# A new stage order for all five engine programs and the load queue of a four-block transformer kernel

## What was changed

Only the position numbers given to in_order are new, on all five programs. The stages, their instructions, their engines and their semaphore waits are the same. The core of the diff:

```diff
--- before.py
+++ after.py
@@ -468,19 +468,19 @@
                 sp.dma_start(out[bass.ts(t, P), :], xs[:, t, :]).then_inc(e_out, 16)
 
             in_order(
-                (rows_in, (0, 1, 3)),
-                (keys_in, (2, 6)),
+                (rows_in, (0, 1, 2)),
+                (keys_in, (3, 5)),
                 (early_in, (4,)),
-                (weights_in, (5, 8, 9)),
-                (context_in, (7,)),
-                (head_query, (10, 13, 18, 22)),
-                (head_out, (11, 14, 20, 23)),
+                (weights_in, (6, 7, 8)),
+                (context_in, (9,)),
+                (head_query, (10, 13, 17, 21)),
+                (head_out, (11, 14, 18, 22)),
                 (late_in, (12,)),
                 (halves_in, (15,)),
-                (tables_in, (16,)),
-                (bias_in, (17,)),
-                (rope_swapped, (19,)),
-                (rope_keys, (21,)),
+                (tables_in, (19,)),
+                (bias_in, (16,)),
+                (rope_swapped, (20,)),
+                (rope_keys, (23,)),
                 (expert_weights, (24, 25)),
                 (results, (26, 27, 28, 29)))
             sp.wait_ge(e_out, 16 * TILES)
@@ -705,33 +705,33 @@
...
-                (zero_corners, (0, 11)),
-                (bias_zero, (1,)),
-                (rstd(g, ln1), (2, 3, 5, 6)),
...
-                (a_values, (8, 10, 19, 20)),
...
-                (bias_scale, (15,)),
-                (bias_parts, (16, 18, 22)),
-                (router_weights, (17,)),
-                (rstd(g, ln2), (21, 24, 29, 35)),
...
-                (b2_scale, (25,)),
...
-                (zero_blocks, (30, 31, 40, 49)),
...
-                (b2_parts, (53, 57, 58)),
...
+                (zero_corners, (5, 7)),
+                (bias_zero, (19,)),
+                (rstd(g, ln1), (2, 3, 4, 8)),
...
+                (a_values, (13, 14, 17, 28)),
...
+                (bias_scale, (20,)),
+                (bias_parts, (21, 24, 25)),
+                (router_weights, (66,)),
+                (rstd(g, ln2), (22, 27, 34, 35)),
...
+                (b2_scale, (18,)),
...
+                (zero_blocks, (0, 1, 16, 23)),
...
+                (b2_parts, (26, 29, 50)),
...
@@ -974,52 +974,52 @@
...
-                (normalise(a, ln1, a_qh), (0, 1, 7, 10)),
-                (k_high, (2, 8)),
-                (a_qevac, (3, 6)),
-                (gates, (4,)),
-                (absolute_sum, (5, 15, 16)),
-                (a_nmax, (9, 17, 28, 39)),
-                (a_exps(0), (11, 19, 31, 41)),
-                (a_exps(1), (12, 20, 32, 42)),
-                (a_exps(2), (13, 22, 34, 46)),
-                (a_exps(3), (14, 23, 35, 47)),
-                (a_oevac, (18, 30, 40, 49)),
...
-                (ternary_out, (25, 27, 38)),
...
-                (wb_high, (29, 48, 62, 80)),
...
+                (normalise(a, ln1, a_qh), (0, 1, 4, 10)),
+                (k_high, (2, 5)),
+                (a_qevac, (3, 7)),
+                (gates, (6,)),
+                (absolute_sum, (8, 13, 16)),
+                (a_nmax, (9, 17, 27, 34)),
+                (a_exps(0), (11, 19, 32, 40)),
+                (a_exps(1), (12, 20, 33, 42)),
+                (a_exps(2), (14, 23, 35, 44)),
+                (a_exps(3), (15, 24, 37, 45)),
+                (a_oevac, (18, 29, 41, 49)),
...
+                (ternary_out, (21, 26, 30)),
...
+                (wb_high, (31, 48, 61, 80)),
...
@@ -1483,61 +1483,61 @@
...
-                (keep_warm, (0, 1, 2, 3, 4, 5, 6, 7, 8, 9, 10, 12, 13, 14, 15, 16, 17, 20, 21, 23, 24, 27, 29, 30, 33, 34, 35, 36, 44, 50, 51, 53, 54, 55, 56, 57)),
-                (a_trans, (11, 22, 41, 60)),
-                (a_pass1(0), (18, 28, 52, 73)),
-                (a_pass1(1), (19, 32, 58, 76)),
-                (a_pass1(2), (25, 38, 66, 81)),
-                (a_pass1(3), (26, 40, 70, 85)),
-                (a_maxT, (31, 48, 74, 92)),
-                (a_scores(0), (37, 61, 79, 94)),
-                (a_scores(1), (39, 62, 80, 95)),
-                (a_scores(2), (42, 64, 83, 98)),
-                (a_scores(3), (43, 65, 84, 99)),
-                (a_weighted(0), (45, 71, 88, 100)),
-                (a_weighted(1), (46, 72, 89, 101)),
-                (a_weighted(2), (47, 77, 90, 103)),
-                (a_weighted(3), (49, 78, 91, 104)),
...
-                (u_product, (63, 82, 110, 125)),
...
-                (b_product, (75, 102, 122, 141)),
...
-                (e_trans, (193, 199, 211, 216)),
...
-                (e_spread(0), (210, 221, 233, 240)),
-                (e_spread(1), (212, 222, 234, 243)),
-                (e_spread(2), (215, 229, 239, 245)),
-                (e_outp(0), (223, 232, 241, 246)),
-                (e_outp(1), (226, 235, 242, 247)),
-                (e_outp(2), (227, 236, 244, 248)))
+                (keep_warm, (0, 1, 2, 3, 4, 5, 6, 7, 8, 9, 10, 12, 13, 14, 15, 20, 22, 23, 26, 27, 29, 30, 31, 38, 39, 40, 41, 42, 44, 45, 46, 47, 48, 50, 52, 53)),
+                (a_trans, (11, 17, 34, 67)),
+                (a_pass1(0), (16, 24, 49, 72)),
+                (a_pass1(1), (18, 28, 54, 74)),
+                (a_pass1(2), (19, 35, 61, 80)),
+                (a_pass1(3), (21, 43, 69, 82)),
+                (a_maxT, (25, 51, 71, 84)),
+                (a_scores(0), (32, 60, 78, 92)),
+                (a_scores(1), (33, 62, 79, 94)),
+                (a_scores(2), (36, 64, 86, 97)),
+                (a_scores(3), (37, 65, 88, 98)),
+                (a_weighted(0), (55, 68, 85, 96)),
+                (a_weighted(1), (56, 75, 89, 100)),
+                (a_weighted(2), (57, 76, 90, 101)),
+                (a_weighted(3), (59, 77, 93, 104)),
...
+                (u_product, (66, 87, 109, 124)),
...
+                (b_product, (81, 103, 120, 139)),
...
+                (e_trans, (188, 202, 209, 223)),
...
+                (e_spread(0), (214, 221, 233, 240)),
+                (e_spread(1), (215, 222, 236, 242)),
+                (e_spread(2), (218, 226, 237, 243)),
+                (e_outp(0), (220, 231, 241, 246)),
+                (e_outp(1), (224, 232, 244, 247)),
+                (e_outp(2), (228, 234, 245, 248)))
...
@@ -1870,66 +1870,66 @@
...
-                (init, (0,)),
-                (init_warm, (1,)),
-                (sums1, (2, 5, 11, 12)),
-                (moments1, (3, 6, 15, 16)),
-                (variance1, (4, 7, 18, 21)),
-                (a_qhigh, (8, 10, 25, 31)),
-                (a_qnlow, (9,)),
-                (k_low, (13, 29)),
...
+                (init, (1,)),
+                (init_warm, (0,)),
+                (sums1, (2, 5, 8, 9)),
+                (moments1, (3, 6, 13, 15)),
+                (variance1, (4, 7, 16, 23)),
+                (a_qhigh, (10, 11, 25, 26)),
+                (a_qnlow, (12,)),
+                (k_low, (14, 27)),
...
-                (a_final, (39, 52, 62, 70)),
...
-                (l_zero, (74,)),
...
-                (w1_low, (132, 146)),
...
+                (a_final, (42, 51, 61, 70)),
...
+                (l_zero, (115,)),
...
+                (w1_low, (148, 157)),
...
                 (b2_rows, (158,)),
...
-                (w2_low, (182, 187)),
...
+                (w2_low, (168, 182)),
```

More of the change, by code:

```diff
@@ L731, in _ @@
[L731 to L734, removed]
+                (zero_corners, (5, 7)),
+                (bias_zero, (19,)),
+                (rstd(g, ln1), (2, 3, 4, 8)),
+                (a_qnlow, (6, 9, 10)),
+                (zero_values, (12,)),
+                (a_values, (13, 14, 17, 28)),
+                (a_keys_late, (11, 15)),
+                (bias_scale, (20,)),
@@ new lines, in _ @@
+                (bias_parts, (21, 24, 25)),
+                (router_weights, (66,)),
+                (rstd(g, ln2), (22, 27, 34, 35)),
+                (f_rparts, (30, 32, 37, 38)),
+                (b2_scale, (18,)),
+                (f_xbias, (31, 33, 45, 46)),
+                (zero_blocks, (0, 1, 16, 23)),
+                (f_round, (36, 40, 44, 51)),
+                (l_keys, (42, 39, 43)),
+                (rstd(g, ln3), (41, 47, 53, 54)),
+                (l_values, (49, 48, 52)),
+                (b2_parts, (26, 29, 50)),
@@ L735, in _ @@
+                (l_plow(0), (55, 57, 61, 67)),
+                (l_plow(1), (56, 58, 62, 68)),
+                (l_clow(0), (59, 63, 69, 72)),
+                (l_clow(1), (60, 64, 70, 73)),
+                (rstd(g, ln4), (65, 71, 74, 78)),
+                (e_comb, (75, 76, 81, 85)),
+                (e_low(0), (77, 82, 86, 89)),
                 (e_low(1), (79, 83, 87, 90)),
@@ L999, in _ @@
[L999 to L1019, removed]
@@ new lines, in _ @@
+                (a_exps(2), (14, 23, 35, 44)),
+                (a_exps(3), (15, 24, 37, 45)),
+                (a_oevac, (18, 29, 41, 49)),
+                (u_out, (22, 36, 52, 65)),
+                (v_out, (25, 38, 54, 66)),
+                (ternary_out, (21, 26, 30)),
+                (wa_high, (28, 43, 59, 70)),
```

(186 more changed lines are left out.)

45 lines of the change are left out of this document (removed).

## The program it belongs to

```python
x = x + tanh(g_xattn[0]) * xattn0(layernorm(x), ctx, ctx)      # 32 query heads, 8 key heads of width 8, softmax
x = x + tanh(g_ffn[0])   * bitffn(layernorm(x), gate, val, out) # ternary weights, 8-bit activations, silu(gate) * val
x = x + tanh(g_xattn[1]) * xattn1(layernorm(x), ctx, Wq, w_kc_q, w_kc_kv, W_qr, W_kr, Wo)  # 16 latent heads with rope
x = x + tanh(g_ffn[1])   * moe(layernorm(x), gate_w, w1, b1, w2, b2)  # 8 experts of width 176, top 2

def bit_linear(x, w, b):
    scale_x = 127.0 / clip(max(abs(x), -1), 1e-5)
    x_dq = clip(round(x * scale_x), -128, 127) / scale_x
    gamma_w = clip(mean(abs(w)), 1e-5)
    return x_dq @ (clip(round(w / gamma_w), -1, 1) * gamma_w).T + b
```

## Where the time went without the edit

| | us |
|---|---|
| time, median of 2 runs | 158.88 (158.74 to 159.01) |
| time of the profiled execution | 159.22 |
| its span, slowest core | 157.4 (all cores 154.4 to 157.4) |
| TensorE matmul busy | 143.8 (91%) |
| VectorE busy | 113.9 (72%) |
| ScalarE busy | 113.5 (72%) |
| GpSimd busy | 90.6 (58%) |
| loaded from HBM | 17.00 MB |

### One profiled run, no edit

One profiled execution on the slowest core, in us unless ns is written; L12 is line 12 of the kernel. 1 busy time (PEld: TensorE's weight loads), 2 busy tenths in 40 slices (PEclk: granted clock), 3 DMA queues, 4 the chain that ended last, 5 costly groups with the idle time before them and its releaser, 6 DMA issues.

```text
span 157.4 us, 4446 instructions; the slowest of 8 cores (154.4 to 157.4 us)
## 1 busy us (share of the span) xinstructions
PE 143.8 (91%) x1670; PEld 105.7 (67%) x1670; DVE 113.9 (72%) x274; ACT 113.5 (72%) x218; POOL 90.6 (58%) x167
## 2 busy tenths in 40 slices
PE   2985998998989999999999799999899999999993
PEld 0252545846644575868876567778489999999982
DVE  5696497979849959989885697937967777954341
ACT  3428699998999567866668998777749989546520
POOL 6417341684175786775455547686547486486660
PEclk9999599999999999999999999999999999999999
DMA  3999999994068993000283600000000000010000
GB/s 79 193 284 341 297 209 350 209 406 168 6 168 227 299 255 123 4 0 2 46 325 89 282 0 4 4 0 4 2 4 0 0 6 4 0 37 2 33 33 33
DMA packets 6948, 17.83 MB, mean 113 GB/s; under 512 B 2000, under 2 KB 3536, under 8 KB 6160
## 3 DMA queue, kind: packets, MB, share of 16 engines
q1 hardware_dynamic: 6928, 17.56, 38.4%
HBM read 17.00 MB, written 0.52 MB: 111 GB/s over the span
## 4 chain that ended last, share of the span: by engine, by line
PE 59%; DMA 12%; DVE 8%; ACT 8%; SPq 6%; issue 4%; POOL 2%; DVEq 0%; POOLq 0%
PE bank L1435 9%; PE bank L1480 8%; DMA arena<-in_w 6%; DMA arena<-in_Wo 6%; PE bank L1263 6%; PE bank L1376 5%; PE bank L1068 4%; PE bank L1311 3%; PE bank L1360 3%; SPq L453 3%; PE bank L1205 2%; PE bank L1232 2%; ACT wgv L754 2%; PE bank L1036 2%; PE bank L1457 1%
## 5 line engine op out<-in xcount | busy, mean ns | idle before, releaser
L213 POOL TENSOR_TENSOR arena<-arena,half 128x1 f32<-128x1 f32 x16 | 10.7, 671 | 14.5 <-DVE arena L202 14.5
L1435 PE MATMUL bank<-arena,w1T 128*128 128x128 f16 x264 | 16.3, 219 | 0.0
L1480 PE MATMUL bank<-w2T,arena 128*128 128x256 f16 x132 | 15.7, 272 | 0.1
L1036 PE MATMUL bank<-wA 128*128 128x512 f16 x36 | 12.9, 493 | 3.1 <-DVE wA L1546 3.1
L688 POOL TENSOR_TENSOR arena<-arena 128x512 f16<-128x512 f32 (+1 forms) x12 | 12.6, 1058 | 5.3 <-ACT arena L973 5.3
L1435 PEld LDWEIGHTS bank<-arena,w1T 128*128 128x128 f16 x264 | 15.2, 98 | 0.1
L1632 DVE TENSOR_REDUCE arena<-bank 128x8 f32<-128x512 f32 x16 | 10.7, 686 | 5.6 <-PE bank L1113 5.6
L1480 PEld LDWEIGHTS bank<-w2T,arena 128*128 128x128 f16 x132 | 12.7, 98 | 1.8 <-POOL arena L688 0.4
L1263 PE MATMUL bank<-arena,wA 128*128 128x128 f16 x192 | 12.4, 220 | 0.7 <-DVE arena L1758 0.7
L230 ACT ACTIVATE arena<-xs,arena 128x256 f32<-128x256 f32 x16 | 9.6, 600 | 4.6 <-POOL arena L215 4.4
L961 ACT ACTIVATE arena<-bank,late 128x128 f32<-128x128 f32 x44 | 12.3, 388 | 0.3 <-PE bank L1435 0.3
(11 more groups left out here) (206 smaller groups left out, 386.4 us busy)
## 6 DMA issues: line engine op xcount, KB each, us to landing
arena<-in_w SPq DMA_DIRECT2D x3, 1024.0 KB, 12.5
arena<-in_Wq SPq DMA_DIRECT2D x4, 512.0 KB, 10.0
arena<-in_Wo SPq DMA_DIRECT2D x4, 512.0 KB, 11.8
arena<-in_Cq SPq DMA_DIRECT2D x4, 384.0 KB, 9.6
arena<-in_w1T SPq DMA_DIRECT2D x1, 1408.0 KB, 7.6
arena<-in_w2T SPq DMA_DIRECT2D x1, 1408.0 KB, 7.2
halves<-in_halves SPq DMA_DIRECT2D x1, 1280.0 KB, 16.8
arena<-in_Dq SPq DMA_DIRECT2D x4, 192.0 KB, 9.2
```

The source lines that it names most:

```text
L213: g.tensor_tensor(ln.rs[:, p, :], ln.ve[:, p, :], half[:, :], ALU.pow).then_inc(ln.rstd, 1)
L1036: pe.matmul(bank[2][:, :], warm[:, 0:P], warm, start=True, stop=True)
L1435: last = pe.matmul(bank[HID4[(p + c) % 2]][:, (j - j0) * P:(j - j0 + 1) * P], w1T[:, wp, k, j * P:(j + 1) * P], xT4[:, p, xp, k, :], start ...
L1480: last = pe.matmul(bank[OUT4[t]][:, 0:D], hs[:, p, hp, j * P:(j + 1) * P], w2T[:, wp, j, :], start=False, stop=(j == EB - 1 and n == 2))
```

## A guess before measuring

TensorE, busy 143.8 of the 157.4 us span, was taken to set the end, with at most 7.2 us to win. The sum was 158.9 - 2.0 + 1.2 - 1.0 = 157.1 us, within 153.5 to 161.0 us.

## On the chip

Run time went up by 3.6%.

The new order makes the kernel slower. It takes 164.71 us (median of 11 runs, 163.81 to 166.51) against 159.0 us before (median of 10); the ratio is 1.0356, with a 95% interval from 1.0325 to 1.0386. One run of the kernel before took 174.5 us; such slower runs, which some of the later kernels have too, are left out of all ratios and of the experiments' times.

A forecast was written before the change was run, and what follows sets the result against it.

The forecast's parts named there:

- 7.2 us between 10 and 150 us are the most that it can win: TensorE's 13.6 us idle, less 3.6 us in the first 10 us and 2.8 us after 150 us, out of reach.
- The gain of up to 2.0 us on ScalarE: At the start, work moved ahead of the first weight matrix's absolute sum fills ScalarE's 1.96 us wait: up to 2.0 us won.
- The 1.2 us given back: Loss of 1.2 us: context loaded behind three matrices, seven more fillers ahead of attention's first weighted product (at most 3.5 us).
- The 1.0 us for packing small holes: Later in the kernel, better packing of small holes was to win 1.0 us more.
- The way to the other side (162.4 us): Late context and moved fillers make holes while ScalarE's chain limits: 3.5 plus some 2 less 2.0 us; slower by over 2%: 0.20.

The follow-up runs named there:

- the other two joins: Two mixed orders: the new up to about 50 us, then that of before, ratio 1.0479; that of before up to about 92 us, then the new, ratio 1.0356.

## Review

### Why the prediction was wrong

**The outcome.** The kernel went from 159.0 to 164.7 us, a ratio of 1.0356. The forecast was 157.1 us, within 153.5 to 161.0. The new order costs at two ends, and the larger share is the late one, about 3.5 of the 5.7 us. With three small things in the start put back (the fillers' operand cleared after the other start values, the weighted products of each tile together, GpSimd's work on the first bias ahead of the second's) the kernel took 162.39 us, a ratio of 1.0221; that is 2.1 of the 5.7 us. With the whole old order up to 50 us it was 1.0247. The other 3.5 us or so remain with the new order behind the start: there TensorE's idle time from 100 to 150 us is 2.7 us in place of 0.7, and its busy time outside the clock is about 1.0 us more. With the whole old start TensorE's last matmul ended 2.2 us later than before: 1.8 us of idle time behind 100 us and 1.0 us of busy time, less 0.4 us that the clock had cost before. No run took the late cost away, so its place is shown and its single causes only in part.

**The step that failed: "7.2 us between 10 and 150 us are the most that it can win", with TensorE's busy time of 143.8 us held as given.** Idle time was treated as the only thing that an order can change. It changed least: 10.8 to 11.6 us in the mean of the cores. Busy time went from 142.2 to 145.9 us with the same 1,670 matmuls. Of these 3.7 us, 2.0 are the clock and 1.7 the weighted products of the first attention; the sum had no term for either. With the fillers' operand cleared first, the fillers ended early, TensorE idled 2.1 to 4.7 us ahead of its first transpose, and the granted clock fell to 0.50 in the slowest core; with that one thing put back, the loss to the clock in the mean of the cores fell from 2.4 to 1.1 us. The products into different quarters of the partitions run side by side only as neighbours (four instructions 0.63 us, eight 0.64 us), and with all of a tile together their time fell from 6.5 to 5.1 us, though other matmuls grew by about as much in that kernel. The warning stood in the profile of before: a granted clock of 0.83 from 10 to 20 us in the slowest core, with 1.00 in all its other windows.

**The gain of up to 2.0 us on ScalarE.** The prediction let the third normalisation, a key cast and an evacuation fill ScalarE's wait for the first weights. The wait went, as said, but the evacuation of the second tile's queries ended at 14.84 us against 14.98 (median of the cores), 0.1 us of the 2.0. Ahead of the low part of its operand GpSimd now had the third tile's rstd, which waits 4.0 us for VectorE and that tile's rows. Only the order of one engine was read, and its items wait for items on others.

**The 1.2 us given back.** This term stood for the later load of the context and for seven more fillers ahead of the first weighted product. The late context cost nothing that shows: the first values were ready 7.9 us later, at 23.5 us, and TensorE waited for them nowhere. The first weighted product began 4.6 us later (23.9 us against 19.3) and its tile's evacuation ended 1.0 us later; the fillers' part in that was not measured. The clock, the split products and the late holes were not in the sum at all.

**The 1.0 us for packing small holes.** Between 20 and 100 us the idle time did fall, by 1.9 us, about twice the term. It was given back behind 100 us, where it rose by 2.0 us: in core 3 the waits are 0.75, 0.59 and 0.47 us around the experts' first transpose, and 0.2 to 0.35 us three times at the router's gates and their spreading. Moving that transpose three places later, in the kernel with the three small things put back, made it 3.0 us slower (165.4 against 162.4 us), as ScalarE then stood 2.3 us at the transpose's evacuation.

**The way to the other side (162.4 us).** It named late context and fillers in front of ScalarE's chain. The direction was right and the mechanism another: the clock, split products, the third head group's weights behind the bias, and the waits behind 100 us. It fell 2.3 us short of the measured time.

**What stays open.** Putting back the start values alone brought the last matmul forward by 1.2 us but not the time (1.0355). Regrouping the weighted products alone brought no time either (1.0369); its trace has the last matmul 1.2 us earlier too, but 1.1 us of that is the clock, which varies from run to run and which this edit does not reach. Both together gave little (1.0312): TensorE waited for the third head group's output weights instead, up to 2.4 us in the slowest core. The bias edit on top took that wait away and brought 1.0221, but it was not run alone. Of the late 3.5 us, 2.0 are idle time and about 1.0 is busy time, most of it in small products; why these take longer in the new order is not shown. The late order was run without a join only behind the new start. Behind the old start, joined at about 50 us, the idle time from 20 to 100 us was that of the kernel before (4.60 against 4.55 us), but the other two joins made holes of 1.9 and 2.7 us of their own. The spans of the slowest cores differ by 4.7 us and the times by 5.7; the rest was not traced.

### What to carry to other kernels

An order on in-order engines changes busy time too: check which small products only run side by side as neighbours, and whether TensorE idles for microseconds just after its fillers. Fillers belong right ahead of the first real matmul: started 1.9 us earlier, with the same number, they moved the idle time to where it cost clock. With their start put back the loss was 1.4 us less in the mean of the cores. Alone that did not change the time here, so count such a gain only when the slowest core shows it. Orders of several engines are one thing: a stage moved on one engine makes another engine, or the load queue, stand in front of ready work, and half of one order joined to half of another can be worse than either (new start with old rest: ratio 1.0479, against 1.0356 and 1).

### What the runs showed of the hardware

- Four f32 matmul instructions of 32 columns by 256 took 0.63 us. Eight, the second four into the other half of the partitions' quarters, took 0.64 us, twelve 1.06 us and sixteen 1.07 us.
- What the lower clock cost differed from core to core of one execution: 1.3 to 4.1 us with the new order, and 1.7 us in two cores and nothing in six with the old one. With the start values put back it was 1.6 to 1.7 us in five cores and nothing in three.
- With a hole of 1.8 us and one of 1.0 us close behind it, in mid-kernel, the mean granted clock was 0.82 from 110 to 115 us and 0.84 from 115 to 120 us in core 0. Three of the other seven cores lost clock there too.
